# Spreading the row scatters over a step, picking the first stacks on the chip, and moving the layer-norm normalisations to GpSimd

## The chip, the cores and the metric

The kernel runs on one core of one Trainium2 chip. The metric is the device time of one execution in microseconds (us), the median of three executions. The profile and the trace come from one further execution.

## The reference

One transformer layer on x of shape (4, 512, 128) in float32, that is four batches of 512 tokens:

```python
x = x + attention(layernorm(x))   # 16 heads of 8 columns, causal, softmax(QK^T / sqrt(128)), then @ ow
x = x + moe(layernorm(x))

def moe(x):                       # 8 experts, 128 -> 512 -> 128, the top 2 of each token
    logits = x @ Wg + bg
    score, idx = top_k(logits, 2); score = softmax(score)
    h = tokens @ W1[e] + b1[e]
    a = gelu(h) if e is even else silu(h)      # exact gelu
    y = a @ W2[e] + b2[e]
    return sum over the two chosen experts of score * y
```

## The kernel before, in words

**Two phases.** First comes attention with gating, then the experts ("tail"). Attention is cut into 16 steps n of one batch and four heads each (batch n // 4). Each step has 12 slots. `plan(n)` writes out by hand what stands in each slot, and each engine runs through the same list `MAIN` and takes its own part of every event, in order. The steps -8 to -1 are the prologue.

**What a step does.** In slot s, `scores` of step n+2 are made by TensorE (L553, bf16, 48 rows: each float32 operand is split into three bf16 parts, and six products of parts lie below one another in `q_stack` and `k_stack`). VectorE adds the causal mask and takes the row maximum (L909, 16 tiles a step). `max_split` on GpSimd splits the maxima (L1264, L1266), TensorE transposes them (L563), ScalarE copies them (L728), and a DMA puts them as two more rows into `q_stack`. `shifted` of step n are the transposed scores less the maxima (L576). ScalarE takes exp (L751), and GpSimd zeroes the diagonal blocks with an affine select (L1256), four times a step: in slots 4, 9, 10 and 11. `pv` of step n-1 multiplies with V and a column of ones (L590) in slots 0, 2, 5 and 8, and waits for those selects (`causal_done`). `out_transpose` of step n-2 (L600) and the division (L932, L934) follow.

**Work of a batch.** `PER_BATCH` places layer norm 1, the projections of Q, K and V, the output projection, layer norm 2, the gate, the choice of two experts, the ranking of tokens (`masks`, `rank`, `place`), the table of blocks (`table`) and the bias part at given steps and slots. A triple ("q_project", -4, 6) reads: for batch b, in step 4b-4, slot 6. One PSUM bank, `ps_shared`, serves all small matmuls in turn: each waits until the one before has been read out (`shared_drained`). Layer norm: statistics on VectorE (L873, L880, L883), the power -1/2 on GpSimd (L1244, `ln1_power`, `ln2_power`), and the normalisation on VectorE (L893, four tiles of 128x128).

**Stacks.** Q and K are split into parts (L728, L739, L917, L923 for batch 0, L1270 and L1272 on GpSimd for later batches), written to DRAM (L451) and read back in stacked order (`load_stacks`, L430). The first scores of all wait for this round trip.

**Spread.** `spread` (L1220) is a GpSimd indirect DMA: it scatters 128 rows of normalised tokens to their place in `x_rows`, the rows sorted by expert. A batch needs eight (two choices, four tiles). They stand in step 4b+7, slot 8, all eight together, ahead of the affine selects of slots 9, 10 and 11 of that step in GpSimd's order. For batch 2 that is step 15, the last.

**Tail.** 39 blocks of 128 rows, one expert each, in beats: load rows and W1 (SP), transpose (L667), up (L676), add b1 (L1112), tanh (L788), multiply (L1122), gelu (L793), down (L687), scale and save (L802), scatter to `y_rows` (L1232). What is left of batch 3 runs between the beats (`PE_TAIL`, `ACT_TAIL`, `DVE_TAIL`, `POOL_TAIL`). 17 blocks can run before batch 3 is spread. The experts' halves for silu (0.5) are found from the table (`scale_s`). At the end `y_rows` is loaded, the two rows of each token are multiplied by its shares (L1136 on VectorE, L827 on ScalarE) and added (L1142).

**Warm-up.** TensorE transposes the identity 18 times (L695) before its first work.

## Time and profile before

| | us |
|---|---|
| median of 3 executions | 375.93 (375.2 to 378.12) |
| profiled execution, own time | 377.32 |
| its span, first to last instruction | 375.6 |
| TensorE busy | 285.2 |
| VectorE busy | 240.4 |
| ScalarE busy | 193.6 |
| GpSimd busy | 156.6 |

A busy time is the sum over the engine's instructions. The shares of the chain of waits are of the span, and say which engine's work stood on the chain that ended last. The granted clock is the share of TensorE's full clock (2.4 GHz) that it was given: 1.00 is 2.4 GHz, and 0.50 is 1.2 GHz.

### The profile page before, as it was taken

What the parts mean: (1) busy time and instruction counts of PE and PEld (TensorE: products, weight loads), DVE (VectorE), ACT (ScalarE), POOL (GpSimd) and SP (SyncE); (2) the same over time, 40 slices, a digit from 0 to 9 for tenths busy, and PEclk for the clock granted to TensorE, in tenths of its full rate; (3) what the DMA queues carried; (4) which work ended last, traced back from release to release, by engine and by line L of the source; (5) the groups of instructions that cost most, each with busy time, mean ns of one, the idle gap of its engine ahead of it and who ended that gap; (6) DMA issues with size and microseconds to landing.
All of it is one profiled execution on the core that took longest, in us unless ns stands there. A gap on an engine that the chain in (4) does not pass through costs nothing.

```text
span 375.6 us, 7038 instructions
## 1 busy us (share of the span) xinstructions
PE 285.2 (76%) x1977; PEld 156.9 (42%) x1977; DVE 240.4 (64%) x952; ACT 193.6 (52%) x429; POOL 156.6 (42%) x232
## 2 busy tenths in 40 slices
PE   5439889999787926877972987973868989999910
PEld 4102333223244301233320343421857978999810
DVE  3439657579787952379994566350689756667607
ACT  1300636458675532266651466560436857888814
POOL 7500252123623365143348034346037754665630
PEclk9555555569998895599885599595898999999975
DMA  5261052222540230161111000601434777665135
GB/s 141 98 190 33 19 170 46 71 72 74 187 123 2 72 106 22 44 197 45 43 50 52 1 3 1 169 20 38 118 103 117 193 193 211 200 198 156 47 125 226
DMA packets 36997, 37.31 MB, mean 99 GB/s; under 512 B 6452, under 2 KB 29398, under 8 KB 36960
## 3 DMA queue, kind: packets, MB, share of 16 engines
q1 hardware_dynamic: 34688, 32.65, 29.7%
q0 software_dynamic: 2272, 4.22, 3.4%
q8 instruction: 17, 0.28, 0.3%
q14 instruction: 20, 0.16, 0.2%
HBM read 24.64 MB, written 12.54 MB: 99 GB/s over the span
## 4 chain that ended last, share of the span: by engine, by line
PE 54%; issue 12%; DVE 11%; POOL 10%; DMA 6%; ACT 5%; SPq 1%; POOLq 0%; ACTq 0%; DVEq 0%
PE banks L590 12%; PE banks L676 8%; PE banks L553 7%; POOL x_rows L1220 6%; PE banks L687 6%; PE banks L576 5%; PE banks L618 4%; PE banks L600 3%; DVE scratch L909 2%; POOL p_t L1256 2%; PE banks L611 2%; PE banks L623 2%; PE banks L648 1%; DMA x_rows<-zeros 1%; DVE qk_rest L917 1%
## 5 line engine op out<-in xcount | busy, mean ns | idle before, releaser
L909 DVE CUSTOM_DVE_ANT_0 scratch<-banks,causal 128x128 bf16<-128x128 f32 (+3 forms) x256 | 113.9, 486 | 44.0 <-PE banks L553 42.7
L751 ACT ACTIVATE p_t<-banks 128x512 f32<-128x512 f32 (+1 forms) x192 | 93.9, 529 | 61.6 <-PE banks L576 61.0
L553 PE MATMUL banks<-k_stack,q_stack 48*128 48x256 bf16 (+3 forms) x256 | 72.4, 371 | 15.0 <-DMA k_stack<-k_planes 9.1
L590 PE MATMUL banks<-p_t,v_ones 128*32 128x128 f32 (+3 forms) x512 | 62.1, 569 | 27.6 <-POOL p_t L1256 25.1
L1256 POOL TENSOR_SCALAR_AFFINE_SELECT p_t<-p_t 128x512 f32<-128x512 f32 x64 | 39.3, 636 | 86.7 <-ACT p_t L751 86.7
L576 PE MATMUL banks<-q_stack,k_stack 50*128 50x128 bf16 (+3 forms) x256 | 70.6, 360 | 0.4 <-ACT p_t L751 0.3
L553 PEld LDWEIGHTS banks<-k_stack,q_stack 48*128 48x128 bf16 x256 | 18.3, 101 | 79.7 <-DVE row_max L909 44.0
L676 PE MATMUL banks<-xt_s,w_s 128*128 128x128 f32 x312 | 44.1, 286 | 6.9 <-ACT xt_s L781 6.8
L1112 DVE TENSOR_TENSOR h_s<-banks,b_s 128x512 f32<-128x512 f32 x39 | 27.0, 692 | 32.2 <-PE banks L676 29.3
L676 PEld LDWEIGHTS banks<-xt_s,w_s 128*128 128x128 f32 x312 | 39.6, 199 | 8.9 <-ACT xt_s L781 8.8
L687 PE MATMUL banks<-w_s,a_s 128*128 x312 | 41.9, 278 | 0.9 <-ACT y_s L802 0.7
L1220 POOL DMA_INDIRECT x_rows<-x2n,slots x32 | 31.6, 988 | 20.8 <-DVE slots L1015 12.2
L687 PEld LDWEIGHTS banks<-w_s,a_s 128*128 128x128 f32 x312 | 38.5, 194 | 1.3 <-issue 1.3
L590 PEld LDWEIGHTS banks<-p_t,v_ones 128*32 128x32 f32 x512 | 11.8, 122 | 51.0 <-POOL p_t L1256 32.1
L793 ACT ACTIVATE a_s<-h_s 128x512 f32 x39 | 24.6, 629 | 14.6 <-DVE a_s L1122 13.7
L1232 POOL DMA_INDIRECT y_rows<-y_s,to_s x22 | 25.7, 1168 | 14.6 <-DVE to_s L1130 10.8
L788 ACT ACTIVATE t_s<-h_s 128x512 f32<-128x512 f32 x39 | 24.5, 629 | 11.1 <-DVE h_s L1112 10.6
L1122 DVE SCALAR_TENSOR_TENSOR a_s<-t_s,h_s 128x512 f32<-128x512 f32 x39 | 26.7, 686 | 0.4 <-PE banks L687 0.3
L576 PEld LDWEIGHTS banks<-q_stack,k_stack 50*128 50x128 bf16 x256 | 21.6, 103 | 11.0 <-issue 5.0
L1232 POOL DMA_INDIRECT y_rows<-y_s,x_s x17 | 17.9, 1050 | 14.7 <-ACT y_s L802 11.7
L909 DVE DVE_READ_ACCUMULATOR2_ANT row_max<- 128x1 f32 x256 | 21.2, 83 | 0.0
L1244 POOL TENSOR_TENSOR rstd<-var_eps,minus_half 128x4 f32<-128x4 f32 x8 | 8.6, 1076 | 20.1 <-DVE var_eps L883 20.0
(151 smaller groups left out, 321.7 us busy)
## 6 DMA issues: line engine op xcount, KB each, us to landing
w_s<-W SPq DMA_DIRECT2D x47, 256.0 KB, 3.0
q_stack<-q_planes SPq DMA_DIRECT2D x32, 96.0 KB, 2.2
k_stack<-k_planes SPq DMA_DIRECT2D x32, 96.0 KB, 2.4
x_s<-x_rows SPq DMA_DIRECT2D x39, 64.5 KB, 2.5
p_t<-y_rows SPq DMA_DIRECT2D x4, 512.0 KB, 4.8
q_planes<-parts SPq DMA_DIRECT2D x4, 384.0 KB, 2.5
k_planes<-parts SPq DMA_DIRECT2D x4, 384.0 KB, 2.5
q_planes<-parts SPq DMA_DIRECT2D x4, 256.0 KB, 2.9
```

Of the source, the lines that this page charges most:

```text
L553: last = nc.tensor.matmul(ps_scores[:, unit % RING, 2 * P * at:2 * P * at + width], q_stack[rows, n % GROUPS, place(r), t * P:(t + 1) * P] ...
L576: last = nc.tensor.matmul(ps_shifted[:, unit % RING, at * width:(at + 1) * width], k_stack[rows, n % GROUPS, place(r), j * P:(j + 1) * P], ...
L590: last = nc.tensor.matmul(ps_pv[32 * r:32 * r + 32, j * P:SEQ], v_ones[:, j, R * (n % GROUPS) + r], p_t[:, n % 2, at:at + PT_WIDTH[j]], st ...
L676: last = nc.tensor.matmul(ps_h[:, s % 2, f * P:(f + 1) * P], w1_s[:, s % STAGED, f * P:(f + 1) * P], xt_s[:, s % 2], start=True, stop=True ...
L687: last = nc.tensor.matmul(ps_y[:, s % 2, 0:P], a_s[:, s % RING_A, 0, f * P:(f + 1) * P], w2_s[:, bass.ds(expert_of(at), 1), f].rearrange(" ...
L751: nc.scalar.activation(p_t[:, n % 2, at:at + size], ps_shifted[:, unit % RING, 0:size], ACT.Exp, scale=SCALE).then_inc(exp_done, 1)
L909: nc.vector.tensor_tensor_reduce(out=scratch[:, count % 4, 0:width], in0=ps_scores[:, unit % RING, 2 * P * at:2 * P * at + width], in1=cau ...
L1112: nc.vector.tensor_tensor(h_s[:, s % RING_A].rearrange("p (f t) -> p f t", f=FT), ps_h[:, s % 2].rearrange("p (f t) -> p f t", f=FT), b1_s ...
L1122: nc.vector.scalar_tensor_tensor(out=a_s[:, s % RING_A, 0], in0=t_s[:, s % 2], scalar=1.0, in1=h_s[:, s % RING_A], op0=ALU.add, op1=ALU.mu ...
L1220: nc.gpsimd.indirect_dma_start(x_rows, bass.IndirectOffsetOnAxis(ap=slots[:, c, t:t + 1], axis=0), x2n[:, c, t], None)\
L1232: nc.gpsimd.indirect_dma_start(y_rows, bass.IndirectOffsetOnAxis(ap=to, axis=0), y_s[:, s % WRITES], None, bounds_check=last_row, oob_is_e ...
L1256: nc.gpsimd.affine_select(out=diag, in_=diag, compare_op=ALU.is_ge, fill=0.0, base=0, pattern=[[0, R], [1, P]], channel_multiplier=-1)\
```

## The change

Seven things change.

1. **Spread.** The eight scatters of a batch move to the next step, one each in slots 0, 1, 2, 3, 5, 6, 7 and 8 of step 4b+8. Those of batch 2 come at the head of the tail, behind all affine selects (`POOL_TAIL[-1]`). `table` is also spread, one event a slot.
2. **First stacks.** The stacks of step 0 no longer take the round trip over DRAM. A 0/1 matrix `pick` copies the rows of the parts to their places by 12 bf16 matmuls of 512 columns (four outputs, three parts each), and VectorE and ScalarE copy the four results to `q_stack` and `k_stack`. K of batch 0 goes to a bank of its own, so it doesn't wait for Q to be read out. GpSimd makes `pick`, and ScalarE fills the ones in the other `k_stack`s.
3. **Normalisation.** GpSimd does layer norm 1 for batches 1 to 3 and layer norm 2 for batches 0 to 2 (`pool_normalises`), 24 instructions of 128x128. VectorE keeps layer norm 1 of batch 0 and layer norm 2 of batch 3.
4. **Order.** `max_split` moves from slot 3 to 2, `max_transpose` from 4 to 5, `out_transpose` from 4 to 1. `v_project` goes from step 4b, slot 10, to step 4b-1, slot 3, with two copies of `v_ones`. Other events move by about a slot.
5. **Shares in the rows.** A row of `x_rows` gets a second extra column, share times 1 or 0.5 (`weigh`, four VectorE instructions a batch). L802 scales by it, so the table drops a third of its product, and the end has no multiplications: two adds of 128x512 for each batch.
6. **Warm-up.** 34 transposes in place of 18, 8 more behind the first `x_transpose`, 4 behind the first `k_project`, and 2 behind each `scores` event of the second half of step 0's and of all of step 1's (36 in all).
7. GpSimd's constants are made in another order (`make_picks`, `clear_operands`, `make_consts`).

```diff
-ROW = P + 1
+ROW = P + 2
-WARM_UP = 18
+WARM_UP = 34
+WARM_ON = 8
-FIRST_AHEAD = 3
+FIRST_AHEAD = 2
...
-        if slot == 3 and valid(n + 1):
+        if slot == 2 and valid(n + 1):
             events.append(("max_split", n + 1, None))
-        if slot == 4 and valid(n + 1):
+        if slot == 5 and valid(n + 1):
             events.append(("max_transpose", n + 1, None))
...
-        if slot == 4 and valid(n - 2):
+        if slot == 1 and valid(n - 2):
             events.append(("out_transpose", n - 2, None))
...
+                if name == "k_project" and batch_at(n, offset) == 0:
+                    events.extend(("first_stack", 0, i) for i in range(R // 2))
...
-    ("ln1_normalise", -7, 2, 2), ("ln1_normalise", -7, 3, 3), ("x_transpose", -5, 10), ("q_project", -4, 6),
-    ("k_project", -4, 8), ("v_project", 0, 10), ("attn_transpose", 5, 6), ("project", 5, 8),
...
-    ("gap_power", 7, 3), ("masks", 7, 4), ("rank", 7, 6), ("place", 7, 7, 0, 1), ("place", 7, 8, 2, 3, 4),
-    ("spread", 7, 8, *range(CHOICES * TILES)), ("table", 7, 9, 0, 1, 2, 3), ("table", 7, 10, 4, 5, 6, 7, 8), ("table", 7, 11, 9, 10, 11),
-    ("share", 7, 11, 0, 1, 2), ("bias", 8, 0, 0, 1), ("bias_transpose", 8, 2), ("bias_project", 8, 6),
+    ("ln1_normalise", -7, 2, 2), ("ln1_normalise", -7, 3, 3), ("x_transpose", -5, 9), ("q_project", -4, 7),
+    ("k_project", -4, 9), ("v_project", -1, 3), ("attn_transpose", 5, 7), ("project", 5, 9),
+    ("ln2_stats", 5, 10, 0, 1), ("ln2_stats", 5, 11, 2, 3), ("ln2_stats", 6, 0, 4),
+    ("ln2_power", 6, 0), ("ln2_normalise", 6, 2, 0), ("ln2_normalise", 6, 3, 1), ("ln2_normalise", 6, 4, 2),
+    ("ln2_normalise", 6, 5, 3), ("x2_transpose", 6, 7), ("gate", 6, 9), ("choose", 6, 10, 0), ("choose", 6, 11, 1, 2),
...
+    ("choose", 7, 4, 11, 12), ("gap_power", 7, 4), ("masks", 7, 5), ("weigh", 7, 6, 0), ("rank", 7, 7),
+    ("weigh", 7, 7, 1), ("share", 7, 8, 0, 1, 2), ("weigh", 7, 8, 2), ("place", 7, 9, 0, 1), ("place", 7, 10, 2, 3, 4),
+    *(("spread", 8, slot, i) for i, slot in enumerate((0, 1, 2, 3, 5, 6, 7, 8))),
+    *(("table", 8, slot, slot) for slot in range(12)),
+    ("bias", 9, 0, 0), ("bias", 9, 1, 1), ("bias_transpose", 9, 3), ("bias_project", 9, 11),
...
 DVE_TAIL
-    (4, 0): [("choose", B3, i) for i in range(13)] + [("masks", B3, None)],
-    (4, 1): [("place", B3, i) for i in range(5)],
+    (4, 0): [("choose", B3, i) for i in range(13)] + [("masks", B3, None), ("weigh", B3, 0), ("weigh", B3, 1)],
+    (4, 1): [("share", B3, i) for i in range(3)] + [("weigh", B3, 2)] + [("place", B3, i) for i in range(5)],
 POOL_TAIL = {
+    -1: [("spread", B3 - 1, i) for i in range(CHOICES * TILES)],
     3: [("ln2_power", B3, None), ("x2_transpose", B3, None)],
-    5: [("gap_power", B3, None)] + [("spread", B3, i) for i in range(CHOICES * TILES)],
+    4: [("gap_power", B3, None)],
+    5: [("spread", B3, i) for i in range(CHOICES * TILES)],
...
+        pool_normalises = lambda stage, n: n > 0 if stage == "ln1_normalise" else n < BATCHES - 1
...
 tensor
+                elif stage == "first_stack":
+                    if i == 0:
+                        pe.wait_ge(pick_ready, 1)
+                        for part in range(2):
+                            pe.wait_ge(part_ready[part], 2)
+                            for at in range(R):
+                                picked(at, part)
+                        pe.wait_ge(part_ready[2], 2)
+                    for side in range(2):
+                        picked(2 * i + side, 2).then_inc(first_filled, 1)
+            def picked(at, part):
+                side = at % 2
+                return nc.tensor.matmul(ps_first[:, at], pick[:, side, part, at - side:at - side + 2].rearrange("p r i -> p (r i)"),
+                                        parts[:, side, part], start=(part == 0), stop=(part == 2), skip_group_check=True)
+            warm(WARM_UP, ps_scores[:, RING - 1])
             for event in MAIN:
                 attention(*event)
+                if stage in ("x_transpose", "k_project") and n == 0:
+                    warm(WARM_ON if stage == "x_transpose" else WARM_ON // 2, ps_scores[:, RING - 1])
+                if stage == "scores" and (n == 0 and i >= NSC // 2 or n == 1):
+                    warm(2, ps_pv)
...
 scalar
+            nc.scalar.activation(k_stack[:, 1:]..., ident..., ACT.Copy, bias=1.0, scale=0.0).then_inc(ones_ready, 1)
+                elif stage == "first_stack":
+                    act.wait_ge(first_filled, 2 * i + 2)
+                    nc.scalar.activation(k_stack[:, 0, i], ps_first[:, 2 * i + 1], ACT.Identity, bias=ones_rows[:, 0:1])\
+                        .then_inc(first_ready[1], 1)
-                nc.scalar.activation(y_s[:, s % WRITES], ps_y[:, s % 2, 0:P], ACT.Copy, scale=scale_s[:, s:s + 1])\
+                nc.scalar.activation(y_s[:, s % WRITES], ps_y[:, s % 2, 0:P], ACT.Copy,
+                                     scale=x_s[:, s % X_RING, P + 1:P + 2])\
...
 vector
+                elif stage == "first_stack":
+                    dve.wait_ge(first_filled, 2 * i + 1)
+                    nc.vector.tensor_copy(q_stack[:, 0, i], ps_first[:, 2 * i]).then_inc(first_ready[0], 1)
+                elif stage == "weigh":
+                    if i == 0:
+                        nc.vector.tensor_tensor(where[:, 0], first, per_tile(half_of), ALU.mult)
+                        mark(nc.vector.tensor_tensor(where[:, 1], second, per_tile(half_of), ALU.mult))
+                    elif i == 1:
+                        mark(nc.vector.tensor_reduce(half_f[:, :, :], where, AX_X, ALU.add))
+                    else:
+                        nc.vector.tensor_tensor(x_weights, half_f[:, :, :], shares[:, n], ALU.mult)\
+                            .then_inc(weights_ready, 1)
             def combine(b):
-                for t in range(TILES):
-                    last = nc.vector.scalar_tensor_tensor(
-                        out=xs[:, b, t], in0=y_f[:, b, t, 0:P], scalar=shares[:, b, 0, t:t + 1], in1=xs[:, b, t],
-                        op0=ALU.mult, op1=ALU.add)
-                dve.wait_ge(weighed, b + 1)
+                mark(nc.vector.tensor_tensor(xs[:, b], xs[:, b], y_f[:, b, :, 0:P], ALU.add))
                 nc.vector.tensor_tensor(xs[:, b], xs[:, b], y_f[:, b, :, P:], ALU.add).then_inc(out_ready, 1)
...
 gpsimd
+                elif stage in ("ln1_normalise", "ln2_normalise") and pool_normalises(stage, n):
+                    if i == 0:
+                        pool.wait_ge(rstd_ready, LN_USE[stage[:3], n])
+                        if n:
+                            pool.wait_ge(shared_filled, filled(transpose, n - 1))
+                            if stage == "ln2_normalise":
+                                pool.wait_ge(rows_spread[n - 1], 16 * CHOICES * TILES)
+                    nc.gpsimd.tensor_scalar(dst[:, i, 0:P], xs[:, n, i], moments[:, i, 0:1], rstd[:, i:i + 1],
+                                            ALU.subtract, ALU.mult).then_inc(normalised, 1)
```

## Rows read from the trace of the kernel before

**Rows 1.** The page: busy time by engine, granted clock in 40 slices, the chain.

```profile
PE 285.2 (76%) x1977; PEld 156.9 (42%) x1977; DVE 240.4 (64%) x952; ACT 193.6 (52%) x429; POOL 156.6 (42%) x232
...
PEclk9555555569998895599885599595898999999975
...
PE 54%; issue 12%; DVE 11%; POOL 10%; DMA 6%; ACT 5%; SPq 1%; POOLq 0%; ACTq 0%; DVEq 0%
```

**Rows 2.** Windows: stretch, its length, busy time by engine, granted clock, DMA.

```profile
core 0: us, PE busy (x) PEld busy (x) DVE busy (x) ACT busy (x) POOL busy (x), PEclk, DMA share, GB/s
...
24.80:38.80 14.00, 13.29 (x40) 3.60 (x41) 12.63 (x62) 1.46 (x3) 0.42 (x2) 0.50 0.27 72
38.80:81.00 42.20, 39.89 (x202) 12.73 (x201) 27.52 (x123) 22.26 (x46) 13.36 (x25) 0.50 0.28 80
81.00:101.10 20.10, 16.98 (x148) 6.85 (x146) 16.46 (x76) 14.27 (x30) 9.69 (x15) 1.00 0.36 112
101.10:133.20 32.10, 27.00 (x232) 11.47 (x230) 28.27 (x132) 20.61 (x44) 9.52 (x21) 0.89 0.23 65
134.90:143.90 9.00, 0.05 (x2) 0.00 (x0) 1.93 (x9) 0.91 (x2) 7.15 (x9) 0.73 0.27 89
143.90:164.30 20.40, 17.16 (x82) 5.74 (x84) 8.49 (x33) 7.90 (x16) 7.40 (x13) 0.62 0.24 79
...
205.10:219.70 14.60, 13.80 (x76) 5.48 (x76) 7.21 (x31) 6.67 (x14) 3.96 (x9) 0.58 0.00 1
```

**Rows 3.** Waits of TensorE from 24 to 263 us: total, times, longest.

```profile
PE banks L590 <- POOL p_t L1256: 25.1, 3, 9.0
...
PE banks L563 <- POOL max_parts L1266: 6.2, 4, 1.9
...
PE banks L623 <- DVE qk_rest L917: 2.6, 3, 1.0
PE banks L600 <- ACT neg_max L728: 2.5, 7, 0.4
```

**Rows 4.** The chain from 8 to 25 us: start, duration, what.

```profile
10.10 2.09 PE banks L618 x2
...
12.84 0.70 DVE qk_rest L917
...
17.05 0.64 ACT parts L739
...
18.11 2.69 DMA q_planes<-parts
...
22.19 2.55 DMA k_stack<-k_planes
```

**Rows 5.** Instructions in order of time: the warm-up, and GpSimd from 133 us.

```profile
1.91 4.09 PE L695 MATMUL banks<-ident 128*128 128x128 f32 x18 [1.91 <-POOL ident L1180]
...
142.30 0.96 POOL L1220 DMA_INDIRECT x_rows<-x2n,slots  x1 [0.30 <-issue]
```

**Rows 6.** Groups by shape: count, busy time, mean ns of one.

```profile
L1256 POOL TENSOR_SCALAR_AFFINE_SELECT p_t<-p_t 128x512 f32<-128x512 f32 x64 | 39.3, 636 | 86.7 <-ACT p_t L751 86.7
L1244 POOL TENSOR_TENSOR rstd<-var_eps,minus_half 128x4 f32<-128x4 f32 x8 | 8.6, 1076 | 20.1 <-DVE var_eps L883 20.0
L1272 POOL TENSOR_TENSOR parts<-qk_rest,parts 128x512 bf16<-128x512 f32 x6 | 6.9, 1154 | 0.5
L1186 POOL TENSOR_SCALAR_AFFINE_SELECT causal<-causal 128x128 f32<-128x128 f32 x1 | 0.3, 292 | 0.1
L893 DVE TENSOR_SCALAR xn<-xs,moments,rstd 128x128 f32<-128x128 f32 x16 | 5.1, 348 | 1.2 <-POOL rstd L1244 1.2
```

**Rows 7.** VectorE from 365 us, and the chain before its last piece.

```profile
365.74 1.14 DVE L1136 SCALAR_TENSOR_TENSOR xs<-p_t,shares,xs 128x128 f32<-128x128 f32 x4 [10.32 <-DMA p_t<-y_rows]
367.12 0.69 DVE L1142 TENSOR_TENSOR xs<-xs,p_t 128x512 f32<-128x512 f32 x1 [0.24 <-ACT p_t L827]
...
372.44 0.69 DVE L1142 TENSOR_TENSOR xs<-xs,p_t 128x512 f32<-128x512 f32 x1
```

More of the change, by code:

```diff
@@ L95 @@
 NMAX = SCORES_BEFORE[NSC]
-FIRST_AHEAD = 3
+FIRST_AHEAD = 2
 PV_SLOT = {0: 0, 2: 1, 5: 2, 8: 3}
 FIRST_STEP = -8
-IN_TAIL = ("table", "share", "bias")
+IN_TAIL = ("table", "bias")
 def batch_at(n, offset):
@@ L197 @@
     (8, 1): [("table", B3, i) for i in range(12, 14)],
-    (13, 0): [("share", B3, i) for i in range(3)],
     (14, 0): [("bias", B3, i) for i in range(2)],
@@ L324, in build @@
         gelu_set = sb("gelu_set", [P, 1])
-        scale_s = sb("scale_s", [P, ALL_BLOCKS])
         y_s = sb("y_s", [P, WRITES, P])
@@ L546, in attention @@
                     unit = NSC * n + i
-                    if i == 0:
-                        pe.wait_ge(stack_loaded[n % 2], 16 * 4 * (n // 2 + 1))
+                    if n and i == 0:
+                        pe.wait_ge(stack_loaded[n % 2], 16 * 4 * ((n + 1) // 2))
+                    if not n:
+                        pe.wait_ge(first_ready[0], place(r) + 1)
+                        pe.wait_ge(first_ready[1], place(r) + 1)
                     if unit >= RING:
@@ L1071, in make_table @@
                 elif i == 11:
-                    nc.vector.tensor_scalar(scale_s[:, begin:end], found[:, 2, 0:S], 1.0, None, ALU.add)
                     if not last_phase:
```

127 lines of the change are left out of this document (78 added, 49 removed).

## The prediction

> **What bounds the kernel now.** I read the page first. The chain of waits is 54% TensorE, 11% VectorE and 10% GpSimd, and TensorE is busy 76% of the span, but its granted clock is 0.5 in slices 2 to 8 and falls there again several times [rows 1]. So the questions are where TensorE waits and where it works at half clock. The windows answer the second. From 24.8 to 38.8 us VectorE is the busier one (12.63 of 14.0 us for the maxima of two steps, 6.3 us a step). From 38.8 to 81 us TensorE is busy 39.89 of 42.2 us at 0.50 (1.2 GHz), VectorE only 27.52, so TensorE at its lower clock is the bound there. In the 52.2 us after that the clock is 1.00 and 0.89, and VectorE (44.73) and TensorE (43.98) are busy alike, some 85%. At full clock the two balance [rows 2]. The waits answer the first: L590, the product with V, waits 25.1 us for GpSimd's affine selects in three waits of up to 9.0 us, and no other wait of TensorE in this phase but the first one on the stacks is near that [rows 3]. The reader sees the cause in order of time: eight scatters, 0.96 us each at 1.26 us distance, the last one at 142.3 us, stand ahead of the selects [rows 5]. In 134.9 to 143.9 us TensorE is busy 0.05 us. Afterwards its clock is 0.62, then, behind the next such stall, 0.58, with TensorE busy 13.80 of 14.6 us [rows 2]. A stall is thus paid twice.
>
> **Start, -6 us.** The first scores start at 24.8 us. The parts are done at about 18.1 us; two DMAs of 2.69 and 2.55 us and their issues follow [rows 4]. Without them: Q's projection at 10.1 us takes 2.09 us at half clock. K's no longer waits for Q to be read out, so it ends 14.3 us at half clock; at full clock both take about half, and end at 12.4. Then 0.60 (as ScalarE's other copies of 512 columns, 0.64), 0.70, 0.64 and 0.70 us for the parts [rows 4] make 15.1 to 16.9. The twelve `pick` products are not in the trace. The nearest are the 18 warm-up transposes, 0.227 us each with both clocks in them [rows 5]; 512 bf16 columns I put between 0.2 and 0.45 us, eight of them partly behind the third parts, so 1.2 to 3.2 us to the first result, and a copy of 0.7 us. The first scores come between 17 and 20.8 us. I take 18.6, in the middle, and 6 us are gained. The new work of GpSimd there (12 small selects, 0.29 us for 128x128 [rows 6], and some memsets, about 4 us in all) and ScalarE's fill lie beside the loading of x and the projections. The scores of step 1 still take the DRAM trip, but have the 6.3 us of step 0's maxima as cover.
>
> **Warm-up transposes, -7 us.** They can only pay by raising the clock. What they cost: 36 in steps 0 and 1 at 0.227 us are 8.2 us of TensorE, beside 12.63 us of VectorE work; TensorE's own work there is 13.29 us at half clock, which includes work overlapped [rows 2], so at half clock up to 5 us come out, and at full clock nothing. What they bring if the clock rises by step 0: the 42.2 us stretch then goes at the pace of VectorE, 27.52 / 0.86 = 32 us (0.86 is VectorE's share in the two stretches at full clock), a gain of 10. From both ends, +5 and -10, I take -7, nearer to the gain, because at 1.00 the clock also held through TensorE's smaller load of 16.98 in 20.1 us.
>
> **Spread, -23 us.** The three waits, 25.1 us [rows 3] and about 2 us of lead-in, go, since the selects no longer stand behind eight scatters; the third was in step 15, and its scatters now run beside the first beats of the tail. What is late next: in step 4b+8 GpSimd has 8 x 1.26 = 10.1 us of scatters, four selects of 0.64 = 2.5 and the split of 0.4, 13 us, and in step 8 also the parts of batch 3, 2 x 1.8 us [rows 5, 6]: 16.6 us in a step of 10 to 11. The select of slot 9 is behind by some 4 us there, and `pv` has two slots of slack for it; I charge 3 us for step 8 and 1 for step 12. In the tail GpSimd is free of scatters about when it gets `ln2_power` of batch 3, for which I charge nothing; with the cover gone it is 1 us.
>
> **Clock behind the stalls, -8 us.** Three stretches follow the stalls at low clock: 20.4 us with VectorE busy 8.49, and 14.6 us with 7.21 [rows 2], and a like one at the end. At full clock TensorE's work in them, 17.16 and 13.80 us, shrinks towards half, but gaps stay, and the first also holds projections with their hand-overs. Bounds 0 and -15. I take half.
>
> **Order, -4 us.** Fewer waits in the turns of the shared bank: `v_project` out of the queue behind K (2.6 us), the max split no longer waited for (6.2), and `out_transpose` away from behind the transposed maxima (2.5) [rows 3]. That is 11.3 us, of which VectorE, at 85%, lets pass a third.
>
> **Normalisation on GpSimd, 0.** VectorE loses 24 x 0.348 = 8.4 us less overlap, all in steps where it is as busy as TensorE; I counted it in the paces above. GpSimd gains 24 instructions of an unseen form. From below the select of 128x128, 0.29 us; from above the power of 128x4 on this engine, 1.08 us, slow for four columns [rows 6]. Nearest is half of L1272, 0.58 us for 256 columns of two inputs; I take 0.5, so 2 us for a group of four. Cover: GpSimd is busy 9.52 of 32.1 us there. They stand behind its selects in order, and `x2_transpose` in slot 7 waits for the last, placed in slot 5. At the upper end a group takes 4.3 us, 2 of them late, 6 groups, +12 us.
> The Trainium skill, page "GPSIMD Engine Reference", section "When to use GPSIMD", sends elementwise work on a tile to VectorE, and gives GpSimd as about twice as slow for two inputs. By it the move is a loss of about 0.35 us an instruction, some +8 us if all of it were on the path. The trace agrees on the price for two inputs (1.154 us for 512 columns against 0.70 on VectorE [rows 4, 6]), but it also shows GpSimd idle where these fall.
>
> **Tail and end, -1.2 us.** VectorE's four blocks of 1.14 + 0.69 us become 2 x 0.69, with 0.24 us of waiting gone from the first, 7.4 us to 5.7 [rows 7]: -1.7. Bounds: if the load of `y_rows` lands late for the last batches, -1; nothing worse, as work only goes. `weigh` and `share` for batch 3 stand before `place`: seven small operations on VectorE and one power of 1.08 us on GpSimd, about 1.5 us, of which the smaller table gives 0.6 back, and `share` elsewhere falls away: +0.5 (0 to +2).
>
> **Sum.** -6 -7 -23 -8 -4 -1.2 = -49.2. Against the profiled execution's own 377.3 us that is 328.1. The median of the executions shown stands 1.4 lower (375.9), so I say 327.
>
> **Rivals.**
> *The clock stays low (340 us).* Speaks for it: TensorE was busy 39.89 of 42.2 us and was still not given more than 0.50, so being busy did not raise it. Then terms two and four are lost, 15 us less about 2. The Trainium skill's page "TensorE: Matmul & The Clock Gate", section "The HAM clock gate", holds that sustained activity opens the gate. By that rule the clock would have risen in this stretch without extra transposes; the trace disagrees with it there. Against this rival: 1.00 was held for 20 us once reached. This is also the case in which the warm-ups don't do what they are for.
> *GpSimd becomes the bound (338 us).* Normalisations at the upper end and scatters that put steps 8 and 12 at GpSimd's 16.6 and 13 us: +12, of which I count 8, and +3.
> *VectorE's pace everywhere (316 us).* Terms at their good ends: -6.5 -10 -26 -13 -4 -2 = -61.5.
> *Slower (411 us).* One mechanism: the tensor-by-column form on GpSimd is handled like the power, which takes 1.08 us for four columns. With X us an instruction, a group of four has some 6 us of cover and the rest stands before `x_transpose`, `x2_transpose` and, in GpSimd's order, before the selects. Six groups cancel 49.2 us from 4X - 6 = 8.2, X = 3.6 us. At X = 5 it is 6 x 14 = 84 us and 411 us. Against it: copies, selects and two-input forms of 512 columns all take 0.6 to 1.15 us, so only the power is slow.
> *No change*, by a mixture of the last with smaller gains.
>
> **How the numbers follow.** Forecast (327) 0.50, low clock (340) 0.22, GpSimd (338) 0.12, VectorE's pace (316) 0.10, no change 0.02, slower 0.04. The range leaves out at most the last two and the far ends: down to 312 (all terms good), up to 346 (low clock with GpSimd's extra price in part). 1% is about what a measurement of this kernel can tell from no change. Faster by more than that: 0.94; within: 0.02; slower: 0.04.
>
> **What would show it.** Start: first L553 near 18.6 us. Warm-up: granted clock 1.00 within two steps of the first scores, and steps 0 to 3 at 8 to 10 us each. Spread: no wait of the V product above 3 us; longest in steps 8 and 9. Clock: no stretch at 0.50 longer than 7 us between 40 us and the tail. Normalisation: GpSimd instructions near 0.5 us. End: from the first loaded batch to the last add 5.7 us in place of 7.4. The prediction is wrong if the clock is still 0.50 in steps 0 to 3, or if a wait on the normalised rows takes the place of that on the selects.

## The result, and the profile after

The changed kernel takes 354.7 us (median of four executions, 350.3 to 364.8) against 375.6 us (374.8 to 378.1) for the kernel before. The ratio is 0.936, with an interval of 0.925 to 0.947: 20 to 28 us faster, where 49 were forecast. The profiled execution of after took 350.3 us, its span is 348.6 us. It stands 27 us below the profiled one of before, and that pair is read below. Some executions fall into a slower state, at a lower granted clock: the medians of this document count them, the ratios leave them out, so where the two differ the ratio is the better measure.

The page of the changed kernel: busy time by engine, the slices of the granted clock, and the groups on which the argument rests (a group's last part is the idle time before it, with its releaser).

```profile
PE 291.3 (84%) x2052; PEld 166.9 (48%) x2053; DVE 234.2 (67%) x931; ACT 191.7 (55%) x416; POOL 177.7 (51%) x274
...
PEclk9976958799958698955878889559978999999975
...
PE 54%; DVE 14%; POOL 10%; issue 9%; ACT 4%; DMA 4%; SPq 3%; POOLq 0%; DVEq 0%; ACTq 0%
...
L1301 POOL DMA_INDIRECT x_rows<-x2n,slots x32 | 32.5, 1015 | 11.9 <-issue 7.9
...
L729 PE MATMUL banks<-ident 128*128 128x128 f32 x82 | 18.3, 363 | 1.9 <-POOL ident L1236 1.9
```

The same groups with their shapes kept apart, for the normalisation on GpSimd and on VectorE:

```profile
L1345 POOL TENSOR_SCALAR xn<-xs,moments,rstd 128x128 f32<-128x128 f32 x12 | 9.4, 792 | 0.0
L1345 POOL TENSOR_SCALAR x2n<-xs,moments,rstd 128x128 f32<-128x128 f32 x12 | 9.4, 790 | 0.0
...
L938 DVE TENSOR_SCALAR xn<-xs,moments,rstd 128x128 f32<-128x128 f32 x4 | 1.2, 364 | 1.2 <-POOL rstd L1320 1.2
```

GpSimd is 21 us busier than before, 18.8 of them the normalisations. TensorE is 6 us busier: the 82 transposes of L729 take 18.3 us where 18 took 4.1 [rows 5], and its other work takes less. The slices of the clock are no longer at 5 from the second to the eighth, but not at 9 throughout either.

Waits of TensorE in the changed kernel from 8 to 245 us (us in total, times, longest), to be read against [rows 3]:

```profile
PE banks L567 <- DVE row_max L954: 6.0, 15, 1.7
PE banks L625 <- POOL x2n L1345: 5.7, 3, 2.0
PE banks L577 <- POOL max_parts L1354: 3.3, 3, 2.1
...
PE banks L604 <- POOL p_t L1334: 1.9, 1, 1.9
```

The 25.1 us for the selects have become 1.9. A wait of 5.7 us for the second layer norm's rows on GpSimd is new, and the maxima's split on GpSimd is still waited for (3.3 us, 6.2 before). The first of these two is what the prediction had named as a sign that it would be wrong: a wait on the normalised rows in place of that on the selects.

Where the 27 us came from, by the start of the first exponential of a step (L751 before, L800 after) in the two traces:

| stretch | before, us | after, us | difference |
|---|---|---|---|
| start to first exponential of step 0 | 37.1 | 37.1 | 0 |
| steps 0 to 7 | 96.4 | 95.9 | -0.5 |
| steps 8 to 11 | 61.6 | 55.3 | -6.3 |
| steps 12 to 15 | 54.7 | 44.8 | -9.9 |
| last exponential to the end | 125.8 | 115.5 | -10.3 |

So, on balance, everything gained lies at the three old stalls. Within steps 0 to 7 a gain and a loss cancel: steps 0 to 4 take 54.2 us in place of 62.9, and steps 5 to 7 take 41.7 in place of 33.5. And of the 8 us by which the first scores start earlier nothing is left at the first exponential. These two losses are the question of the experiments.

### The profile page after: what moved, and what is told of

It is laid out like the page before. It is cut to its first block, busy times and chain, and to the rows that moved or that the text cites. A ratio compares the mean times of both kernels' runs of the same rounds, so it can differ in the third digit from the quotient of the medians.

```text
span 348.6 us, 7208 instructions
## 1 busy us (share of the span) xinstructions
PE 291.3 (84%) x2052; PEld 166.9 (48%) x2053; DVE 234.2 (67%) x931; ACT 191.7 (55%) x416; POOL 177.7 (51%) x274
## 4 chain that ended last, share of the span: by engine, by line
PE 54%; DVE 14%; POOL 10%; issue 9%; ACT 4%; DMA 4%; SPq 3%; POOLq 0%; DVEq 0%; ACTq 0%
PE banks L604 10%; PE banks L710 8%; PE banks L567 7%; PE banks L721 5%; PE banks L729 4%; DVE scratch L954 4%; PE banks L590 4%; POOL p_t L1334 3%; POOL x2n L1345 2%; PE banks L625 2%; PE banks L614 2%; POOL x_rows L1301 2%; PE banks L663 2%; PE banks L657 2%; PE banks L651 1%
## 5 line engine op out<-in xcount | busy, mean ns | idle before, releaser
L800 ACT ACTIVATE p_t<-banks 128x512 f32<-128x512 f32 (+1 forms) x192 | 94.0, 530 | 64.2 <-PE banks L590 63.8
L567 PE MATMUL banks<-k_stack,q_stack 48*128 48x128 bf16 (+3 forms) x256 | 68.5, 344 | 8.2 <-DVE row_max L954 6.0
L590 PE MATMUL banks<-q_stack,k_stack 50*128 50x128 bf16 (+3 forms) x256 | 69.6, 350 | 2.5 <-DMA q_stack<-neg_max 2.4
L604 PE MATMUL banks<-p_t,v_ones 128*32 128x128 f32 (+3 forms) x512 | 60.4, 556 | 1.9 <-POOL p_t L1334 1.9
L567 PEld LDWEIGHTS banks<-k_stack,q_stack 48*128 48x128 bf16 x256 | 18.5, 98 | 69.7 <-DVE row_max L954 38.0
L1173 DVE TENSOR_TENSOR h_s<-banks,b_s 128x512 f32<-128x512 f32 x39 | 27.0, 691 | 22.4 <-PE banks L710 18.8
L1301 POOL DMA_INDIRECT x_rows<-x2n,slots x32 | 32.5, 1015 | 11.9 <-issue 7.9
L1313 POOL DMA_INDIRECT y_rows<-y_s,to_s x22 | 25.3, 1150 | 14.8 <-DVE to_s L1191 10.9
L844 ACT ACTIVATE a_s<-h_s 128x512 f32 x39 | 24.5, 629 | 14.7 <-DVE a_s L1183 13.9
L839 ACT ACTIVATE t_s<-h_s 128x512 f32<-128x512 f32 x39 | 24.6, 630 | 11.1 <-DVE h_s L1173 10.5
L590 PEld LDWEIGHTS banks<-q_stack,k_stack 50*128 50x128 bf16 x256 | 20.3, 101 | 13.9 <-ACT p_t L800 6.8
L604 PEld LDWEIGHTS banks<-p_t,v_ones 128*32 128x32 f32 x512 | 11.5, 120 | 22.5 <-issue 17.0
L954 DVE DVE_READ_ACCUMULATOR2_ANT row_max<- 128x1 f32 x256 | 21.3, 83 | 0.0
L729 PE MATMUL banks<-ident 128*128 128x128 f32 x82 | 18.3, 363 | 1.9 <-POOL ident L1236 1.9
```

Of the source, the lines that this page charges most:

```text
L567: last = nc.tensor.matmul(ps_scores[:, unit % RING, 2 * P * at:2 * P * at + width], q_stack[rows, n % GROUPS, place(r), t * P:(t + 1) * P] ...
L590: last = nc.tensor.matmul(ps_shifted[:, unit % RING, at * width:(at + 1) * width], k_stack[rows, n % GROUPS, place(r), j * P:(j + 1) * P], ...
L604: last = nc.tensor.matmul(ps_pv[32 * r:32 * r + 32, j * P:SEQ], v_ones[:, n // GROUPS % 2, j, R * (n % GROUPS) + r], p_t[:, n % 2, at:at + ...
L729: nc.tensor.transpose(bank[:, 0:P], ident[:, :], ident[:, :])
L800: nc.scalar.activation(p_t[:, n % 2, at:at + size], ps_shifted[:, unit % RING, 0:size], ACT.Exp, scale=SCALE).then_inc(exp_done, 1)
L954: nc.vector.tensor_tensor_reduce(out=scratch[:, count % 4, 0:width], in0=ps_scores[:, unit % RING, 2 * P * at:2 * P * at + width], in1=cau ...
```

## The experiments

The kernels were measured in four sets, each beside executions of the kernel before: 377.6 us in the first set, 377.3 in the second, 378.4 in the third, 377.4 in the fourth. A ratio is that to the kernel before of the same set, with its interval; 1% of it is 3.8 us. None was formed for the second set, nor for the kernel with the scatters over two steps. Lengths of steps are those of one profiled execution of each kernel.

### The changed kernel again

> The changed kernel again, as the yardstick of this set. Both theories: about 354 us, with a spread of several us from run to run that follows the mean granted clock (in the four runs so far 0.834 gave 350.3 and 0.774 gave 364.8).

Measured: 353.5 us, ratio 0.933 (0.928 to 0.939). This is the base of the next three. Step lengths of the changed kernel are those of its first profile, of 350.3 us.

### Normalisations on VectorE

```diff
-        pool_normalises = lambda stage, n: n > 0 if stage == "ln1_normalise" else n < BATCHES - 1
+        pool_normalises = lambda stage, n: False
```

> The changed kernel with all normalisations back on VectorE. Theory 1 (GpSimd's order is the new wait: 0.79 us an instruction, with the split of the maxima and the selects behind it): two of the three groups in steps 5, 6 and 10 stood on the chain with 3.1 us each, and the clock behind them, so 6 to 10 us less, about 346. Theory 2 (what is missing is TensorE's clock alone, and GpSimd only looks like the cause): within 2 us of the changed kernel, as VectorE takes 1.4 us a group in its place.

Measured: 346.9 us (339.8 to 357.3), ratio 0.903 (0.896 to 0.909), 6.6 us below the base by medians and 3.1%, some 12 us, by the ratios. In the profiled execution (342.9 us) steps 5, 6, 14 and 15 take 9.7, 11.3, 8.4 and 8.1 us in place of 14.0, 13.1, 11.5 and 10.4: 11.5 us less in four steps. Groups that GpSimd did fall into steps 1, 5, 6, 10 and 14, and step 15 follows the last of them; steps 1 and 10 differ by 0.1 and 1.0 us. Moving them there was a loss.

The chain of the changed kernel in step 6 shows how (start, duration, what):

```profile
105.18 1.22 POOL p_t L1334 x2
106.40 1.22 issue
...
107.66 1.03 POOL rstd L1320
108.69 0.17 POOL max_parts L1352
...
108.93 0.22 POOL max_parts L1354
109.15 1.56 POOL x2n L1345 x2
110.71 0.60 POOL p_t L1334
111.31 1.57 POOL x2n L1345 x2
112.88 0.14 issue
113.01 0.63 PE banks L625 x4
```

The power of the variance, the split of the maxima, four normalisations and a select run one after the other, and the transpose of x2 starts when the last is done. With the rows on VectorE, they could start as soon as the power was there, beside the split and the select. GpSimd is not short of time on the whole; it is short of it between the power and the transpose.

### No transposes behind the scores

```diff
-                if stage == "scores" and (n == 0 and i >= NSC // 2 or n == 1):
-                    warm(2, ps_pv)
```

> The changed kernel without the 36 transposes behind the scores of steps 0 and 1; those before the first scores stay. Theory 1: these cost 4 to 5 us (from the first scores to the first exp it took 20.4 us with them, 12.3 in the kernel before), and the clock rises anyway or is lost to the next gap, so 2 to 5 us faster. Theory 2: they raise the clock; without them it stays at 0.50 until about step 4 as in the kernel before, and the kernel is 4 to 8 us slower.

Measured: 345.3 us (337.7 to 351.8), ratio 0.898 (0.890 to 0.905), 8.2 us below the base by medians and 3.6%, some 13 us, by the ratios. The ratio rests on two executions, 337.7 and 340.3 us. In the profiled execution (345.0 us) the first exponential starts at 31.6 us in place of 37.1, and every later step begins 5.3 to 6.4 us earlier, at about the same length. The 36 transposes brought nothing in the steps behind them. The 37.1 us was even a good case: in the profiles of the other three kernels with these transposes the first exponential starts at 40.1 to 41.3 us, and in seven without them, which keep the other 46, at 31.6 to 33.3. The chain of the changed kernel between its first scores and its first exponential:

```profile
20.59 0.37 PE banks L729 x2
...
21.27 0.42 PE banks L729 x2
...
22.12 0.62 PE banks L729 x2
...
34.67 0.37 PE banks L729 x2
```

17 of the 18 pairs stand on the chain: 0.37 us at full clock and 0.62 at half, 8.1 us in all. And the clock fell to 0.50 in the midst of them, between 21.3 and 22.1 us, and rose again at 31.7 us, for 10.2 us. Without them it is at 0.50 from 18.7 to 59.6 us in the profiled execution, yet steps 0 to 4 take 53.5 us in place of 54.2. Steps 0 and 1 of the changed kernel, and then of this one up to 54 us (stretch, length, busy time by engine, granted clock, DMA):

```profile
37.10:61.10 24.00, 19.41 (x111) 5.62 (x114) 17.41 (x81) 12.96 (x30) 13.68 (x23) 0.74 0.31 92
31.60:54.00 22.40, 22.01 (x102) 6.36 (x100) 16.53 (x78) 13.07 (x30) 12.05 (x19) 0.50 0.32 95
```

At 0.50 TensorE is busy all the time and bounds these steps. At 0.74 it is busy 19.41 of 24.00 us, and the chain leaves it from 53.2 to 60.4 us for SyncE's issues and the DMA that brings the maxima. So what the clock gave back there was spent waiting.

### Scatters in one block again

```diff
-    *(("spread", 8, slot, i) for i, slot in enumerate((0, 1, 2, 3, 5, 6, 7, 8))),
+    ("spread", 7, 10, *range(CHOICES * TILES)),
...
-    -1: [("spread", B3 - 1, i) for i in range(CHOICES * TILES)],
```

> The changed kernel with each batch's eight scatters together again, behind the last place operation in slot 10 of step 4b+7, ahead of the selects of slot 10 and 11; for batch 2 in the last step. Theory 1: the block costs 9 us of standing TensorE in each of three places, but steps 8 and 12 lose 10 us of GpSimd work each, so 15 us slower. Theory 2 (a stall is paid again in clock): 25 us slower, near the kernel before.

Measured: 375.8 us (373.4 to 377.7), ratio 0.995 (0.989 to 1.001). With the block back, all that the change gained is gone. TensorE's largest wait in this kernel from 24 to 263 us (25.1 us in three waits in the kernel before [rows 3]):

```profile
PE banks L576 <- POOL max_parts L1353: 19.6, 5, 8.1
```

The block stops the queue at another instruction, the split of the maxima: the wait is shorter by 5.5 us and the time is the same.

### Parts of the change alone, and two left out together

In the kernel before, only the scatters one to a slot:

```diff
-    ("spread", 7, 8, *range(CHOICES * TILES)),
+    *(("spread", 8, slot, i) for i, slot in enumerate((0, 1, 2, 3, 5, 6, 7, 8))),
...
+    -1: [("spread", B3 - 1, i) for i in range(CHOICES * TILES)],
```

> The kernel before with only the scatters moved: one each in slots 0, 1, 2, 3, 5, 6, 7 and 8 of the next step, batch 2's at the head of the tail. By my prediction's term -23 us, and -8 of clock behind the stalls: 345. If GpSimd's order takes the place of the stall: 355 to 360, with waits of the V product in steps 8 and 9.

Measured: 354.0 us (350.8 to 358.1), 23.3 us below the kernel before of that set. This part alone gives what the whole change gives.

In the kernel before, two transposes behind each score of the second half of step 0 and of step 1:

```diff
+                if stage == "scores" and (n == 0 and i >= NSC // 2 or n == 1):
+                    for _ in range(2):
+                        nc.tensor.transpose(ps_pv[:, 0:P], ident[:, :], ident[:, :])
```

> The kernel before with only the two transposes behind each scores event of the second half of step 0's and all of step 1's. By my prediction's term: clock 1.00 by step 0, about -5 us. If their cost at half clock eats what they bring: within 2 us of the kernel before, with the first exp some 4 us later and steps 1 to 4 shorter.

Measured: 387.1 us (384.3 to 389.6), 9.8 us above. The first exponential starts at 46.2 us in place of 37.1. The chain shows the pairs at 0.62 us from 28.5 to 46 us, beside scores of 0.43 to 0.54:

```profile
28.53 0.62 PE banks L704 x2
29.15 0.43 PE banks L553
29.58 0.62 PE banks L704 x2
...
45.00 0.62 PE banks L704 x2
```

In the kernel before, the 24 normalisations on GpSimd:

```diff
+                elif stage in ("ln1_normalise", "ln2_normalise") and pool_normalises(stage, n):
...
+                    nc.gpsimd.tensor_scalar(dst[:, i, 0:P], xs[:, n, i], moments[:, i, 0:1], rstd[:, i:i + 1],
+                                            ALU.subtract, ALU.mult).then_inc(normalised, 1)
```

> The kernel before with only the normalisations of layer norm 1 of batches 1 to 3 and of layer norm 2 of batches 0 to 2 on GpSimd. By my prediction: 0. If GpSimd's order is what costs: 3 to 8 us slower, as the split of the maxima for the next step stands behind two normalisations (1.6 us) more.

Measured: 388.4 us (385.3 to 390.5), 11.1 us above. Its instructions take 820 and 792 ns, and steps 6, 10 and 14 take 15.9, 16.0 and 15.2 us in place of 12.5, 10.8 and 12.4.

The changed kernel with both edits further up, `pool_normalises` always false and the transposes behind the scores left out:

> The changed kernel with the normalisations on VectorE and without the transposes behind the scores. If the two effects are separate, the sum of both single changes; theory 1 says 8 to 12 us faster than the changed kernel (343), theory 2 about 5 us slower than it.

Measured: 331.9 us (331.8 to 334.9), and on another chip, in the third set:

> The changed kernel with the normalisations on VectorE and without the 36 warm-up transposes behind the scores, a second time on another chip and in more rounds, as the base for the three kernels beside it. It took 331.9 us (331.8 to 334.9). Both theories: 330 to 336.

333.2 us (332.5 to 334.0), ratio 0.882 (0.878 to 0.886). Left out together the two parts give 21.6 us by medians (353.5 to 331.9) and 5.1%, some 19 us, by the ratios (0.933 to 0.882). That is less than the 12 and 13 us that each gives alone, and how the 19 us split between them is not settled to better than some 5 us. In the profiled executions (spans of 348.6 and 330.1 us) 4.3 of the 18.5 us lie ahead of the first exponential (32.8 in place of 37.1), and 13.6 in steps 5, 6, 14 and 15, which take 10.6, 9.9, 8.4 and 6.5 us.

The comparison with b_spread_over of the same set says what the parts that no run takes out are worth. The first stacks, the order, the earlier `v_project`, the shares in the rows and the other 46 transposes lie between 354.0 and 331.9 us: 22 us together.

### The other transposes, and the first layer norm alone

The edit is `WARM_UP = 0` and `WARM_ON = 0` (34 and 8), so that the 46 transposes ahead of and behind the first products go as well:

> As the base beside it, but without the 46 other warm-up transposes (34 ahead of everything, 8 and 4 behind the first transposes of x and K's projection). Theory A, they stand in time in which TensorE has nothing to do, and the clock that they hold up (1.00 till 20.5 us) is worth only what the projections of Q and K take less: without them first scores at 17 to 19 us in place of 16.7 and 331 to 335 us in all. Theory B (rival), transposes that hold the clock up are worth their time at the start: the clock is 0.50 from 9 us as in the kernel before, the first scores come at 20 us or later, and the time is 336 to 340. A third way, they delay x's transposes as those behind the scores delayed the maxima: 1 to 3 us less, 328 to 331.

Measured: 335.1 us (333.3 to 351.1), ratio 0.887 (0.881 to 0.893), 1.8 us above its base with overlapping intervals. The first scores start at 17.53 us in place of 16.52, the first exponential at 34.5 in place of 33.3. The row of the granted clock hardly tells the two apart, 0.98 and 1.00 from 8 to 20 us. The durations do. Q's and K's projection in this kernel, and then in the base:

```profile
9.75 2.07 PE banks L631 x2
11.82 1.31 PE banks L636 x2
...
10.13 1.13 PE banks L631 x2
11.25 0.87 PE banks L636 x2
```

So without the 46 transposes Q's projection ran at half clock and K's in part, whatever the row says. They bring full clock for these products, 1.4 us on the chain, and 1 to 2 us in all, and no run shows a cost of theirs.

The edit is `pool_normalises = lambda stage, n: n > 0 and stage == "ln1_normalise"`, the first norm of batches 1 to 3 on GpSimd:

> As the base beside it, but the first layer norm of batches 1 to 3 (12 of the 24 instructions) is normalised on GpSimd; the second layer norm stays on VectorE. Both together cost 13.4 us (345.3 against 331.9). Theory A, each of the groups costs what its rows are late for the next transpose, and the first norm's group shows in step 5 alone (13.9 us against 9.7 to 10.6): 335 to 337 us. Theory B (rival), the loss is the second norm's, with x2's transpose two slots behind its last row, and step 5's is only moved there by a shift in time: 331 to 334 us.

Measured: 335.2 us, ratio 0.887 (0.882 to 0.892), +2 us with overlapping intervals. In the profiled execution, one of 347.0 us, step 5 takes 14.0 us in place of 10.9, but step 7 13.6 in place of 15.3, and step 0 began 1.6 us earlier.

With `n < BATCHES - 1 and stage == "ln2_normalise"` in its place, the second norm of batches 0 to 2:

> The changed kernel without the 36 transposes behind the scores and with only the second layer norm of batches 0 to 2 (12 instructions) on GpSimd, the first on VectorE. Against 331.9 and 333.2 us with both on VectorE, 335.2 with the first norm alone on GpSimd (+2 us) and 345.3 with both. Theory A, the loss is the second norm's, because its rows come behind selects on GpSimd and x2's transpose stands two slots behind the last of them: +9 to +12, 341 to 345 us. Theory B (rival), the two groups only cost together, when GpSimd is late from the one it has no slack for the other: each alone +2 to +4, 334 to 338 us.

Measured: 341.8 us, ratio 0.907 (0.902 to 0.912), 8.6 us above the base (333.2), 2.5% by the ratios. Its waits of TensorE hold the row of the changed kernel again:

```profile
PE banks L625 <- POOL x2n L1343: 5.5, 3, 2.0
```

So the second norm costs most, and the first little. The plan gives a likely reason, which no run tests by moving the slots. The first norm's last row is placed in slot 3 of step 4b-7, two steps ahead of its transpose. The second's is placed in slot 5 of a step and its transpose in slot 7.

### Scatters over two steps

One scatter in every third slot:

```diff
-    *(("spread", 8, slot, i) for i, slot in enumerate((0, 1, 2, 3, 5, 6, 7, 8))),
+    *(("spread", 8 + i // 4, (1, 4, 7, 10)[i % 4], i) for i in range(CHOICES * TILES)),
```

> As the base beside it, but the eight scatters of a batch stand one in every third slot of two steps (slots 1, 4, 7, 10 of steps 4b+8 and 4b+9) in place of eight slots of one. In the base's trace GpSimd is the chain from 118.6 to 137.1 us: eight scatters of 0.97 + 0.30 us, four selects, two remainders and two products of batch 3's parts; then TensorE stands at half clock till 167. Theory A, GpSimd's queue in step 8 is what is late, and the clock falls behind it: steps 8 to 11, 57.2 us in the base, become 47 to 50 and step 12 and 13, 22.8 us, stay, so 323 to 326 us in all. Theory B (rival), the work of these steps (projections of batch 3, gate and rank of batches 0 and 1) is bound by TensorE and VectorE and would be late anyway: 57.2 falls by less than 3 us, 329 to 334 us.

Measured: 334.5 us, 326.6 to 343.0, a spread too wide to tell it from its base, though its two fastest executions, 326.6 and 330.9 us, lie below all of the base's. In the profiled execution steps 8 to 11 take 53.6 us, against 57.3 and 50.7 us in the two of the base, so the expected 47 to 50 did not come. (The 54.1 to 55 us that the last expectation below gives for other executions are wrong; these are the values.) The chain of this kernel in step 8 shows why:

```profile
128.10 0.61 POOL parts L1356
...
128.79 1.15 POOL parts L1358
...
130.10 1.00 POOL x_rows L1299
...
131.76 0.55 POOL parts L1356
...
132.40 1.16 POOL parts L1358
...
134.31 1.01 POOL x_rows L1299
135.33 0.65 POOL p_t L1332
...
136.15 0.98 POOL x_rows L1299
137.13 0.22 POOL max_parts L1350
```

Batch 3's remainders and products (L1356, L1358) come at 128.1 us, when Q's projection is there, and at 128.6 in the base's first profile, whose step 8 begins at nearly the same time. Three scatters still stand among them, and the split for the next step comes at 137.1 us, with eight in a row at 136.5. So the scatters were moved away from where GpSimd had time, and not from where it had none.

Four scatters ahead of that stretch and four behind it:

```diff
-    *(("spread", 8, slot, i) for i, slot in enumerate((0, 1, 2, 3, 5, 6, 7, 8))),
+    *(("spread", 8, slot, i) for i, slot in enumerate((0, 2, 4, 6))),
+    *(("spread", 9, slot, i + 4) for i, slot in enumerate((5, 7, 9, 11))),
```

> The changed kernel with both normalisations on VectorE and without the 36 transposes, and the scatters of a batch in slots 0, 2, 4, 6 of step 4b+8 and 5, 7, 9, 11 of step 4b+9. With one in every third slot over the two steps three scatters still stood among the four operations for batch 3's parts, from 128.1 to 137.5 us, where GpSimd was without a pause, and the split for step 10 came at 137 us as before. Theory A, the end of this stretch is set by what GpSimd does from 128.1 on: without the three scatters there the split comes at 133 to 134 us, and steps 8 to 11 (57.2 us, 54.1 to 55 in the other executions and with the scatters over two steps) become 49 to 51: 326 to 330 us. Theory B (rival), the stretch is bound by TensorE at half clock, 148 to 167 us, which holds gate, rank and projections: the split comes earlier, the time stays at 331 to 335.

Measured: 326.3 us (324.1 to 331.1), ratio 0.869 (0.864 to 0.874), against 0.882 (0.878 to 0.886) for the base. Steps 8 to 11 take 43.3 us, less than the 49 to 51 expected. The split for step 10 comes 13.7 us behind the start of step 8, in the base 17.8 us. Windows over steps 7 to 11 of this kernel (stretch, length, busy time by engine, granted clock, DMA), and then the windows of the base's second execution over the same steps:

```profile
core 0: us, PE busy (x) PEld busy (x) DVE busy (x) ACT busy (x) POOL busy (x), PEclk, DMA share, GB/s
107.50:122.60 15.10, 11.53 (x94) 4.54 (x92) 11.89 (x61) 8.26 (x17) 3.84 (x8) 0.84 0.16 47
122.60:133.20 10.60, 10.07 (x81) 3.40 (x73) 7.99 (x35) 7.23 (x18) 8.74 (x12) 0.89 0.40 123
133.20:144.20 11.00, 9.57 (x84) 4.30 (x84) 10.51 (x46) 7.20 (x18) 8.12 (x13) 1.00 0.63 194
144.20:154.20 10.00, 8.87 (x85) 3.85 (x82) 9.21 (x46) 6.77 (x15) 5.10 (x11) 1.00 0.13 41
154.20:165.90 11.70, 8.50 (x86) 3.66 (x82) 11.10 (x55) 7.45 (x16) 4.98 (x9) 1.00 0.18 54
```

```profile
109.00:124.30 15.30, 11.72 (x94) 4.55 (x94) 11.91 (x61) 8.26 (x17) 3.83 (x8) 0.83 0.16 46
124.30:135.40 11.10, 10.13 (x77) 3.41 (x73) 8.16 (x34) 7.38 (x17) 9.47 (x13) 0.89 0.42 130
135.40:152.30 16.90, 13.18 (x84) 5.80 (x84) 10.37 (x46) 7.65 (x18) 8.82 (x14) 0.70 0.39 123
152.30:162.70 10.40, 9.27 (x85) 4.18 (x83) 9.34 (x46) 6.85 (x16) 3.71 (x9) 0.92 0.11 31
162.70:175.10 12.40, 10.47 (x86) 4.00 (x86) 11.13 (x58) 7.56 (x17) 4.91 (x9) 0.78 0.16 45
```

The reader sees step 9 at 11.0 us and full clock where the base has 16.9 us and 0.70, with nearly the same busy time of VectorE (10.51 and 10.37). Steps 10 and 11 follow at 1.00. This kernel beats both kernels of the case, by 13% and, ratio against ratio, 7%.

## Why the prediction was wrong

The sum was -49.2 us and -27.0 us came in the profiled pair, -21 by medians. Step by step:

- **Start (-6).** Right in its working, better in size: the first scores start at 16.73 us in place of the 18.6 forecast. Q's projection took 1.12 us, K's 0.87, six of the products with `pick` 1.48 us on the chain, all at clock 1.00. The gain is 8.1 us at the first scores. Without the transposes 3.8 to 5.5 of it reach the first exponential (33.3 to 31.6 us in place of 37.1); `v_project`, moved ahead of it, takes 1.72 us on the chain there. With them nothing did.
- **Warm-up transposes (-7).** The step that failed first, and it has two halves. The price, 36 at 0.227 = 8.2 us, was right (8.1 us on the chain, 17 of the 18 pairs), but I took VectorE's maxima as cover, "up to 5 at half clock, and at full clock nothing". TensorE is the later engine in these slots, also at full clock (0.37 us a pair on the chain). And the gain, put at 10 us, was 0: the clock fell during them and again at 41.9 us. I rated the clock's worth by "the stretch then goes at the pace of VectorE"; steps 0 to 4 without the transposes, at 0.50 up to 59.6 us, were as fast, since in the changed kernel the chain waits for DMAs instead. The term is +8 with the norm on VectorE (ratios 0.903 and 0.882) and +8 (medians) to +13 (ratios) beside it (a_no_score_warm), at least 15 us off. The upper bound of +5 was too low as well, since it counted on cover.
- **Spread (-23).** Right in its mechanism: the move alone gives -23.3 in the kernel before, and -22.3 as the difference of a_spread_block and the changed kernel. These hold whatever the clock behind the stalls gave too, so this term and the next, -31 together, came to -23. In the profiled pair of b_spread_over 5.1 of its 26.4 us lie ahead of step 8, where the two kernels do the same work. The three stalls went as described, the third beside the tail, which is 10.3 us shorter (9.1 in b_spread_over). The 4 us charged to steps 8 and 12 were too low for step 8: steps 8 and 9 still take 29.1 us, 39.5 before.
- **Clock behind the stalls (-8).** Did not come behind the first stall. In the changed kernel the half clock after step 8 lasts from 148 to 165 us, before from 139 to 159. I had taken the stall as gone; GpSimd's 16.6 us of work in step 8, worked out in the term above, was itself a stall, if a smaller one: TensorE is busy 5.33 of 8.00 us from 140 to 148 us, and the low clock follows. e_spread_apart shows that there was something to gain: 7 us by medians, 5 by the ratios. In step 9 TensorE's busy time falls from 13.18 us at 0.70 to 9.57 at 1.00, and its idle time from 3.7 to 1.4 us; how much of the gain is clock and how much the collision itself no run separates.
- **Order (-4).** No run isolates it. By rows, the wait for the split of the maxima fell from 6.2 to 3.3 us. But start, order and end together were forecast at -11.2, and b_spread_over and the kernel without the two lossy parts differ by 22.1 us (354.0 and 331.9). In their profiles the largest piece of it, 15.3 us, lies in steps 12 to 15 (53.1 and 37.8 us). So the term was most likely too small; how much of the 22 us is order, start or clock stays open.
- **Normalisation on GpSimd (0).** The second step that failed. The instruction took 0.79 us and not 0.5; it lies inside the bounds (0.29 and 1.08). A group is 3.2 us instead of 2.0. The cover ("GpSimd is busy 9.52 of 32.1 us") was a share of a long stretch; between power and transpose there is none. I had the mechanism and its size, "2 of them late, 6 groups, +12 us", as the upper end. Measured were +12 by the ratios (a_vector_norm; +6.6 by medians), +6 without the transposes (0.898 and 0.882, on two executions), +8.6 for the second norm alone, and +11.1 by medians in the kernel before. As the row nearest I had taken half of L1272, by elements; the right reading was that this engine's two-input form stands at 1.65 times VectorE's, and VectorE's own 0.348 us for the very instruction [rows 6] times that is 0.57, still low. The measured factor is 0.79 / 0.35 = 2.3. The Trainium skill, page "GPSIMD Engine Reference", section "When to use GPSIMD", gives about twice as slow for two inputs and "roughly line-rate" for one. This instruction reads one tile and two columns, and by its measured 2.3 it goes with the first. By that rule the sum was some +8 us if all of it were on the path, near what was measured, and I had weighed it away with idle time of the engine.
- **Tail and end (-1.2).** The adds at the end take 5.4 us (from 340.69 to 346.09) in place of 7.4, where 5.7 were forecast. `weigh` and `share` were not told apart.

The two failed terms stood in the sum at -7 and 0, and together they measured +19 (ratios 0.933 and 0.882). With them the sum is -49.2 + 7 + 19 = -23, between the -21 of the medians and the -27.0 of the profiled pair. That the rest fits is in part luck. Without the two parts the forecast would have been 334 us, and the kernel takes 331.9 to 333.2; but in it the terms for the scatters and the clock behind them are 8 us short by b_spread_over, and start, order and end give 22 us in place of 11.2. Two errors of opposite sign cancel.

Of the rivals, "the clock stays low" (340 us) and "GpSimd becomes the bound" (338 us) each described one of the two losses, and I gave a time for either alone. Both came, and the transposes cost their price on top of their lost gain. No case held the two together, and so the range ended at 346. The second rival had both of its parts right: the second layer norm's rows are waited for, and GpSimd's queue holds up steps 8 and 9. "VectorE's pace" and "slower" did not happen; the slower rival needed 3.6 us an instruction.

The Trainium skill, page "TensorE: Matmul & The Clock Gate", section "The HAM clock gate", holds that sustained activity releases the throttle. In the changed kernel the row of the clock disagrees once more: TensorE is on the chain without a pause of more than 0.05 us from 19.6 to 30.9 us, and the clock falls in it and stays at 0.50 for 10.2 us.

## What to carry to other kernels

Idle time of an engine over a long stretch is no cover for a chain of small instructions between two events: lay out, in order, what the queue holds between what releases the group and what waits for it. Here a filler instruction on the engine that was already the later one cost its whole duration, whatever it was meant to do for the clock, and 46 such instructions in idle time ahead of the first scores cost nothing that a run shows; take them only where the trace shows the engine idle. Before a higher clock is given a price, look for what the chain would wait for next. When a block of slow DMA issues is spread out, look for what else of that queue falls into the same slots, and put them around it: evenly is not the same as apart.

## What the runs showed of the hardware

The recorded clock can be wrong until it first changes. In the three kernels made from the kernel before, the row shows 1.00 from the start; here b_score_warm:

```profile
PEclk9999999999997795579895559687796999999975
```

But its scores of 512 columns take 609 ns from 24.5 to 37 us, and those of the kernel before, whose row shows 0.50 there, 608 ns. A pair of transposes takes 0.62 us in it, as at 0.50 in the changed kernel. Where the row and the durations differ, the durations are to be trusted: TensorE was at half speed there. d_no_warm is a fourth case, with its 2.07 us for Q's projection under a row of 0.98.

This also bears on the mean clock of an execution. In the second set the kernel before took 377.4 us with a mean of 0.774 and 376.5 us with 0.861. An estimate from the profile of before, where 0.50 lasts 71.6 us: the same stretch recorded as 1.00 would raise the mean by 0.5 * 71.6 / 375.6 = 0.095, and the two means are 0.087 apart. So the two need not have differed in their clock at all. The changed kernel did differ, in time as well: 350.3 us at 0.834 and 364.8 at 0.774.

TensorE came to full speed at about 59 us in b_spread_over (products of 512 columns take 0.60 us at 57.0 and 0.39 at 59.0), and at 80.9 us in the profiled execution of before. Up to step 7 the two do the same work, and steps 1 to 3 took 26.7 us in place of 33.5. So the clock is worth 7 us in these steps, in the order of the kernel before. The transposes stood ahead of them, from 20 to 38 us, and did not keep it up.
